# One-head attention: the local targets of a group are spread by TensorE into a PSUM bank and compared there by VectorE in four pieces, with three sum banks instead of four

### What is the reference?

```python
def _gat_conv(x, W, a_src, a_dst, b, src, dst, n):      # layer 0, one head
    xw = x @ W
    e = leaky_relu((xw @ a_src)[src] + (xw @ a_dst)[dst], 0.2)
    m = segment_max(e, dst, num_segments=n)
    ex = exp(e - m[dst])
    s = segment_sum(ex, dst, num_segments=n)
    alpha = ex / (s[dst] + 1e-16)
    return segment_sum(alpha[:, None] * xw[src], dst, num_segments=n) + b
...
h = maximum(_layernorm(x), 0); x = x + layer0(h, ...)   # GCN, then _gat_conv
h = maximum(_layernorm(x), 0); x = x + layer1(h, ...)   # gated messages
h = maximum(_layernorm(x), 0); x = x + layer2(h, ...)   # concatenated messages
h = maximum(_layernorm(x), 0); x = x + layer3(h, ...)   # attention with 8 heads
```

### What was edited?

For the one-head attention alone, the DMA now brings a group's local targets into one partition of `dloc_T`. TensorE multiplies a row of 128 ones with 512 of them at a time, which spreads them over the 128 partitions of PSUM bank 3; VectorE compares each such piece with the partition's number and writes a quarter of `onehot_T`. This is done four times a group, for group g+2, in the second half of the steps of group g, where the kernel before made `onehot_T` of group g+1 in one operation at the start of group g. Bank 3 is no longer a sum bank, so the sums go round three banks. The constants `ones_bf` (128 ones in one partition) and its wait are new and not shown.

```diff
@@ -23,7 +23,9 @@
 ROUND = 2 * GROUP
 STEPS = -(-(E // P + REAL_TILES) // ROUND) * ROUND
 ROUNDS = STEPS // ROUND
-SUM_BANKS = {1: (0, 1, 2, 3), HEADS: (0, 1, 3)}
+SUM_BANKS = {1: (0, 1, 2), HEADS: (0, 1, 3)}
+SPREAD_BANK = 3
+TURNS_OF_GROUP = {1: 4, HEADS: 1}
 RING = 3
 TURNS = ROUNDS // RING
 LEFT = ROUNDS - RING * TURNS
...
@@ -348,6 +351,7 @@
         eight |= {k: STEPS for k in ("mm", "added")}
         eight |= {k: ROUNDS for k in ("as_tr", "linked", "joined", "back", "turned", "small", "old", "rho", "rho_mm", "rescale",
                                       "own_col", "ad_sum")}
+        eight["turned"] = TURNS_OF_GROUP[1] * ROUNDS
         eight |= {k: 2 * ROUNDS for k in ("row_tr", "col_tr", "ad_mm", "ex")}
         eight |= {"scan": 4 * ROUNDS, "edge": 48 * ROUNDS, "dloc_in": 16 * ROUNDS, "parts": 1, "primed": 1}
         g4 = Phase("g4", g1, eight)
...
@@ -545,6 +549,11 @@
                 sp.wait_ge(*ph.at("primed", 1))
                 span = spans[:, 0:2 * 17 * heads].rearrange("p (a h k) -> p a h k", a=2, h=heads)
                 for g in range(ROUNDS):
+                    if heads == 1:
+                        if g > 0:
+                            sp.wait_ge(*ph.at("turned", 4 * g))
+                        sp.dma_start(dloc_T[0:1, :], dloc_rows[g * SG:(g + 1) * SG].rearrange("(o e) -> o e", o=1)
+                                     ).then_inc(ph("dloc_in"), 16)
                     if g > 0:
                         sp.wait_ge(*ph.at("scan", 4 * g))
                     sp.dma_start(reset_T[0:heads * ROUND, :],
...
@@ -552,10 +561,11 @@
                     for a in range(2):
                         sp.dma_start(span[:, a, :, 1 - a:17 - a], span_rows[a:a + 1, ROUND * g:ROUND * (g + 1)].unsqueeze(1)
                                      .broadcast_to([1, heads, ROUND])).then_inc(ph("edge"), 16)
-                    if g > 0:
-                        sp.wait_ge(*ph.at("turned", g))
-                    sp.dma_start(dloc_T, dloc_rows[g * SG:(g + 1) * SG].rearrange("(o e) -> o e", o=1)
-                                 .broadcast_to([P, SG])).then_inc(ph("dloc_in"), 16)
+                    if heads > 1:
+                        if g > 0:
+                            sp.wait_ge(*ph.at("turned", g))
+                        sp.dma_start(dloc_T, dloc_rows[g * SG:(g + 1) * SG].rearrange("(o e) -> o e", o=1)
+                                     .broadcast_to([P, SG])).then_inc(ph("dloc_in"), 16)
 
 
             with sp.Fori(0, EARLY // 2 - 1) as m:
...
@@ -1300,7 +1311,7 @@
 
                 def targets(g, tile_of, half, reused):
 
-                    pe.wait_ge(*ph.at("turned", g + 1))
+                    pe.wait_ge(*ph.at("turned", TURNS_OF_GROUP[heads] * (g + 1)))
                     if reused:
                         pe.wait_ge(*ph.at("ad_sum", g))
                     for k in range(GROUP):
...
@@ -1309,6 +1320,14 @@
                                                 start=True, stop=True)
                     done.then_inc(ph("ad_mm"), 1)
 
+                def spread_targets(g, q, very_first=False):
+
+                    pe.wait_ge(*ph.at("dloc_in", 16 * (g + 1)))
+                    if not very_first:
+                        pe.wait_ge(*ph.at("turned", 4 * g + q))
+                    nc.tensor.matmul(banks[SPREAD_BANK], ones_bf[:, :], dloc_T[0:1, q * 4 * P:(q + 1) * 4 * P],
+                                     start=True, stop=True).then_inc(ph("spread"), 1)
+
                 def tiles_of(g):
                     return step_values(mybir.EngineType.PE, 0, ROUND * g, ROUND, NT - 1)
 
...
@@ -1324,12 +1343,18 @@
 
                 pe.wait_ge(*ph.at("parts", 1))
                 sources(0, 0, 0, False)
+                if heads == 1:
+                    for q in range(4):
+                        spread_targets(0, q, q == 0)
                 end_rows(0)
                 tile_of = tiles_of(0)
                 for half in range(2):
                     targets(0, tile_of, half, False)
                 end_cols(0)
                 maxima(0)
+                if heads == 1:
+                    for q in range(4):
+                        spread_targets(1, q)
                 sources(1, 0, 1, True)
 
                 sums = SUM_BANKS[heads]
...
@@ -1364,6 +1389,8 @@
                                 end_cols(g + 1)
                             if k == 9:
                                 maxima(g + 1)
+                        if heads == 1 and after > 1 and k in (8, 10, 12, 14):
+                            spread_targets(g + 2, (k - 8) // 2)
                     if after == 1:
                         sources(g + 1, it + (b + 1) // RING, (b + 1) % RING, True)
                         end_rows(g + 1)
...
@@ -1834,15 +1861,18 @@
                     nc.vector.tensor_tensor_scan(fwd[0:n, :], reset_T[0:n, 0:P], banks[4][0:n, 0:P], LOW,
                                                  ALU.add, ALU.max).then_inc(ph("scan"), 1)
 
-                def step_backward(g, reused):
+                def target_onehots(g, q, reused):
+
+                    dve.wait_ge(*ph.at("spread", 4 * g + q + 1))
+                    if reused:
+                        dve.wait_ge(*ph.at("ad_mm", 2 * g))
+                    nc.vector.tensor_scalar(onehot_T[:, q * 4 * P:(q + 1) * 4 * P], banks[SPREAD_BANK], iota_col[:, 0:1], None,
+                                            ALU.is_equal).then_inc(ph("turned"), 1)
+
+                def step_backward():
 
                     nc.vector.tensor_tensor_scan(both[0:n, ::-1], reset_T[0:n, P:0:-1], banks[4][0:n, P - 1::-1], LOW,
                                                  ALU.add, ALU.max).then_inc(ph("scan"), 1)
-                    if heads == 1:
-                        dve.wait_ge(*ph.at("dloc_in", 16 * (g + 1)))
-                        if reused:
-                            dve.wait_ge(*ph.at("ad_mm", 2 * g))
-                        nc.vector.tensor_scalar(onehot_T, dloc_T, iota_col[:, 0:1], None, ALU.is_equal).then_inc(ph("turned"), 1)
 
                 def link_carry():
 
...
@@ -1971,7 +2001,10 @@
 
                 parts_of_nodes(ph, heads)
                 step_forward(0, False)
-                step_backward(0, False)
+                step_backward()
+                if heads == 1:
+                    for q in range(4):
+                        target_onehots(0, q, False)
                 link_ends(0)
                 link_scans()
                 link_out(0, False)
...
@@ -1985,6 +2018,8 @@
                 exponents(0)
                 old_exponent()
                 if heads == 1:
+                    for q in range(4):
+                        target_onehots(1, q, True)
                     for k in range(ROUND):
                         step_onehot(0, 0, k, False)
                 weights(0, 0, False)
...
@@ -2002,7 +2037,7 @@
                         step_forward(g + 1, True)
                     rescale(g, regs[0])
                     if after > 1:
-                        step_backward(g + 1, True)
+                        step_backward()
                     if heads > 1:
                         scale(b, 1)
                     made()
...
@@ -2037,12 +2072,14 @@
                                 exponents(g + 1)
                             if k == 14:
                                 old_exponent()
+                        if heads == 1 and after > 1 and k in (9, 11, 13, 15):
+                            target_onehots(g + 2, (k - 9) // 2, True)
                         if heads > 1 and k in (3, 7):
                             scale(b, 2 + k // 4)
                     if after == 1:
                         link_carry()
                         step_forward(g + 1, True)
-                        step_backward(g + 1, True)
+                        step_backward()
                         link_ends(g + 1)
                         link_scans()
                         link_out(g + 1, True)
```

More of the change, by code:

```diff
@@ L161, in gnn_four_layers @@
         iota_col = sb("iota_col", [P, 1])
+        ones_bf = sb("ones_bf", [1, P], BF16)
         srcI = sb("srcI", [P, STEPS], I32)
@@ L681, in _ @@
             pool.memset(ones[:, :], 1.0).then_inc(consts, 1)
+            pool.memset(ones_bf[:, :], 1.0).then_inc(consts, 1)
             pool.memset(b_gat[:, D:D + 1], 0.0).then_inc(consts, 1)
@@ L1148, in _ @@
         def _(pe):
-            pe.wait_ge(consts, 12)
+            pe.wait_ge(consts, 13)
             pe.wait_ge(spread_in, 1)
@@ L1571, in _ @@
                                            op0=ALU.mult, op1=ALU.add).then_inc(codes, 1)
-            dve.wait_ge(consts, 12)
+            dve.wait_ge(consts, 13)
             for a, distance in enumerate((-1.0, float(P - 1))):
```

### What does the profiler show before the change?

One profiled execution on the slowest core, in us unless ns is written; L12 is line 12 of the kernel. 1 busy time (PEld: TensorE's weight loads), 2 busy tenths in 40 slices (PEclk: granted clock), 3 DMA queues, 4 the chain that ended last, 5 costly groups with the idle time before them and its releaser, 6 DMA issues. The chain is left out here.

```text
span 3252.8 us, 53675 instructions
## 1 busy us (share of the span) xinstructions
PE 2406.0 (74%) x10212; PEld 1689.4 (52%) x10213; DVE 2220.7 (68%) x6595; ACT 1425.8 (44%) x2917; POOL 2174.3 (67%) x2266
## 2 busy tenths in 40 slices
PE   4799999836655663888888898888887637777761
PEld 3566666624443442666666676666665424444440
DVE  6666666546666677666666546777777558888888
ACT  4222222213333335566656455444444446555551
POOL 4677777467777764777777317777774277777755
PEclk9899999967878785999999999999999867776775
DMA  5555555544444452888888514444443144444441
GB/s 149 181 172 172 172 169 169 120 121 128 125 125 127 128 120 77 270 260 262 262 259 261 109 60 131 129 128 127 129 129 57 59 129 136 131 137 131 133 74 39
DMA packets 241356, 471.44 MB, mean 145 GB/s; under 512 B 51099, under 2 KB 151239, under 8 KB 241212
## 3 DMA queue, kind: packets, MB, share of 16 engines
q0 software_dynamic: 101248, 278.25, 32.0%
q1 hardware_dynamic: 139964, 191.78, 17.5%
HBM read 397.35 MB, written 72.48 MB: 144 GB/s over the span
## 5 line engine op out<-in xcount | busy, mean ns | idle before, releaser
L1722 DVE TENSOR_TENSOR acc<-acc,psum 128x256 f32 (+2 forms) x2080 | 875.5, 421 | 392.7 <-PE psum L1201 262.4
L1201 PE MATMUL psum<-G,onehot 128*128 128x256 f32 x2496 | 773.5, 405 | 149.1 <-DVE acc L1722 124.0
L1201 PEld LDWEIGHTS psum<-G,onehot 128*128 128x128 f32 x2496 | 429.5, 191 | 382.0 <-DVE acc L1722 281.3
L712 POOL DMA_INDIRECT G<-table_msg,srcI x416 | 395.7, 951 | 172.0 <-issue 88.6
L712 POOL DMA_INDIRECT G<-table_gcn,srcI x416 | 394.4, 948 | 166.0 <-issue 102.0
L712 POOL DMA_INDIRECT G<-table_gate,srcI x416 | 407.2, 979 | 146.4 <-issue 90.1
L1498 PE MATMUL psum<-Q,H 128*128 x832 | 215.3, 405 | 32.7 <-ACT H L1077 32.6
L924 ACT ACTIVATE HT<-HT 128x512 f32<-128x512 f32 x104 | 65.5, 630 | 369.4 <-DVE HT L1731 369.4
L1097 ACT ACTIVATE G<-G 128x1024 f32<-128x1024 f32 x104 | 109.9, 1057 | 268.0 <-DVE G L2209 268.0
L1233 PE MATMUL psum<-w_gate,HT 128*128 128x256 f32 x832 | 219.1, 386 | 0.0
L1355 PE MATMUL psum<-G,onehot 128*128 128x258 f32 (+1 forms) x576 | 211.5, 508 | 5.9 <-DVE acc L1722 2.4
(11 more groups left out here) (326 smaller groups left out, 4961.2 us busy)
## 6 DMA issues: line engine op xcount, KB each, us to landing
H<-gate_rows SPq DMA_DIRECT2D x416, 128.0 KB
gate_rows<-HT SPq DMA_DIRECT2D x52, 512.0 KB, 3.3
HT<-dloc_rows SPq DMA_DIRECT2D x52, 512.0 KB, 4.1
gate_rows<-Q SPq DMA_DIRECT2D x46, 512.0 KB, 3.6
H<-dloc_rows SPq DMA_DIRECT2D x26, 512.0 KB, 4.1
HT<-in_edge_attr SPq DMA_DIRECT2D x52, 128.0 KB
G<-table_gcn,srcI POOLq DMA_INDIRECT x416
G<-table_gate,srcI POOLq DMA_INDIRECT x416
```

The source lines that it names most:

```text
L712: pool.indirect_dma_start(out=places[b][:, k, 0:width], out_offset=None, in_=table, in_offset=bass.IndirectOffsetOnAxis(ap=srcI[:, step:st ...
L1201: nc.tensor.matmul(banks[4 + k % 2][:, 0:D], onehot[:, k, :], G[:, k, 0:D], start=True, stop=True).then_inc(ph("mm"), 1)
L1722: nc.vector.tensor_tensor(acc[:, bass.ds(reg, 1), 0:width], acc[:, bass.ds(reg, 1), 0:width], banks[sums_in[k % len(sums_in)]][:, 0:width] ...
```

### What were the times without the change?

| what | value |
|---|---|
| time, median of 3 runs | 3253.94 us |
| profiled execution: time, span in the trace | 3254.81 us, 3252.8 us |
| busy over the span: PE, PEld, DVE, ACT, POOL | 74%, 52%, 68%, 44%, 67% |
| busy from 850 to 950 us, inside the one-head attention: PE, PEld, DVE, ACT, POOL | 60.09, 40.99, 64.23, 34.65, 76.63 us |
| same stretch: granted clock of TensorE, share of the DMA engines | 0.76, 0.45 |
| groups in the one-head attention: first and last start of L1845 (26 of them) | 693.7 and 1221.9 us |

### Did it help?

The edit hardly moved the run time (+0.39%).

The kernel with the change took 3267.98 us (median of 5 runs, 3261.23 to 3271.49), the kernel before 3254.77 us (5 runs, 3251.57 to 3257.16): a ratio of 1.0039, with a 95% interval of 1.0024 to 1.0054. So it is about 13 us slower, where 17 us less were expected.

What follows compares the result with a forecast made beforehand. GpSimd's gathers were taken to bound the one-head attention: about 17 us should go with the comparison and broadcast, while 2 to 3 us more work a group fits VectorE's slack. Expected 3237 us, between 3229 and 3246 us.

Steps and rivals of the forecast that it cites:

- 17 us less: One-head attention gathers: removing the bf16 comparison from SBUF and the broadcast should take about 17 us off the time.
- the gathers set the pace before: One-head attention: GpSimd's gathers follow one another with 0.30 us between them, while VectorE stands idle 5.91 us a group.
- one comparison a group held them up: Gather beside the 2048-target bf16 comparison: 1.95 us instead of 0.94; that comparison or the broadcast delays GpSimd about 1 us.
- a second cause: The 512 KB broadcast, said to start when the comparison ends, as the alternative source of GpSimd's delay of about 1 us.
- The danger that the prediction named: Four PSUM comparisons delay GpSimd some 0.7 us each: 1.8 us more a group, 47 us in all, 3301 us; slower: 0.05.
- 2 to 3 us more in a group that has 5.9 us free: VectorE's and TensorE's added work a group, 2 to 3 us, should fit in 5.9 us free, less 0.7 us.
- Four short matmuls: TensorE's added spreads in each group, counted with some waiting for three banks within the 2 to 3 us more.
- The reserve: VectorE's idle time a group, 5.91 us, until TensorE, which has waited for gathers, goes on; added work matters only beyond it.
- the spreads of the first two groups: Before the first sum, targets are spread one piece at a time; this may cost a microsecond or two once, if anything.

### Why was the prediction wrong?

**Main cause.** TensorE could not spread the next 512 targets over the partitions before VectorE had compared the last 512, since there is one bank for them. The spread stood at the head of TensorE's queue, and the sums behind it waited with it; VectorE then waited for those sums. These waits, on top of the longer comparisons, raised a group's own work (the length of the 24th of 26 groups, which does not wait for gathers) from 15.41 to 20.51 us. That is above the 20.17 us in which the gathers of a group now come, by the mean group of a kernel, run on a second chip, in which they set the pace again. That kernel issues the second to fourth spread one step later, with no other difference. Its own work a group was 17.83 us and it took 3242.03 us, against 3262.04 us for the kernel before on that second chip: the loss of 0.4% became a gain of 0.6%.

**Right: the gathers set the pace before, and one comparison a group held them up.** The prediction said that a gather of 0.94 us takes 1 us longer beside the comparison of 2048 bf16 targets. In the trace of before, each of the 25 comparisons that had a gather beside it lengthened it, to between 1.24 and 1.96 us; after the change the longest gather took about 1.3 us. The three groups of gathers were busy 414.7 us before and 397.3 us after, 17.4 us less, which is the size forecast; with the spreads one step later the kernel was 20 us faster than the one before, on the second chip. The Trainium skill, "SBUF — State Buffer", section "Who interferes with whom", says that VectorE in a two-port mode, which a `tensor_scalar` can enter, and GpSimd contend for an SBUF port pair that they share, and that whichever issues first blocks the other. The lengthened gathers agree. A gather that blocked the comparison does not show: that took 0.71 to 0.72 us in every group, also in the 15 of 25 where the gather had begun first.

**Left open, and partly misread: the comparison or the broadcast.** The 512 KB broadcast of the targets was left open as a second cause, and said to start when the comparison ends. The trace of before (queue of SyncE) has it issued 9.4 us after the comparison began at 904.03 us, when the lengthened gather had long ended:

```profile
913.45 0.34 SPq L557 DMA_DIRECT2D HT<-dloc_rows  x1
```

With the comparison done as a `tensor_tensor` of 2.25 us and the broadcast untouched, the gather beside it, in the group from 899 us on, took 3.19 us and the kernel 3293.48 us, 31.4 us more than the kernel before on the same chip. So the comparison does it.

**Right: comparisons from PSUM leave GpSimd alone.** The danger that the prediction named was that these would hold up gathers too, at 47 us. They did not: from the first group's sums to the end of the phase, the 121 gathers with such a comparison beside them averaged 0.96 us, as did the 261 others.

**The step that failed: "2 to 3 us more in a group that has 5.9 us free".** VectorE's own part of this was sized well. Four comparisons keep it 0.67 us each and the old one 0.65 us, so 2.0 us more, and with three banks and four comparisons but one spread a group the own work was 17.89 us (17.83 us with all four spreads, three of them one step later). Three banks alone gave 15.84 us, 0.4 us more than four. What was left out is the alternation at the bank: 20.51 less 17.89 us, about 2.6 us more a group. "Four short matmuls" were priced by their length, 0.38 us, and not by what they wait for and what stands behind them in the queue. So the extra was 5.1 us, not 2 to 3.

**The reserve was not 5.9 us either.** VectorE waits 0.80 us (before) and 0.65 us (after) for the same matmul at the start of the 25th group, where no gathers are waited for, so some 0.7 us of the 5.9 us was never free. What a group could take on was 20.17 less 15.41 us, about 4.8 us, and 5.1 us is more. Besides, in five groups of the kernel after, each three groups from the last, VectorE stands 3.45 to 4.04 us at the first instruction of a group; in the one that begins at 907.67 us the matmul that it needs was done at about 904.3 us. These are the starts of the second to sixth turn of the loop over three groups. The wait of 5.4 to 6.2 us for the gathers before the change was long enough to hide such a stop. The forecast needed room for it and gave none.

**Where the 13 us come from.** Between the first and the 24th group's start, 18 groups take 20.55 us instead of 20.84 (5 us less; the 21.1 us worked out from the starts of L1845 take in a longer first and last step), and the five with the stop 23.57 us (14 us more). The 24th group, which waits for no gathers and so had its whole own work on the path already, costs 5.1 us. The first group starts 1.8 us later; with one spread a group, on the second chip, it started only 0.4 us earlier than that, so the spreads of the first two groups, which come one by one before it, hardly explain this, and the cause stays open. The last two groups cost 0.8 us. That is 16 us to the end of the phase; the rest of the program after it is 3 us shorter, for which no cause was looked for.

**Part of the 2.6 us is the clock, which fell behind these waits.** In the 24th group of the kernel after, VectorE stood 0.45, 0.65 and 1.44 us for sums behind a spread, 2.5 us together. TensorE's granted clock was 1.00 (2.4 GHz) at the first two of these waits and 0.50 (1.2 GHz) at the third, where two sums took 1.23 us; at 1.00 two had taken 0.70 us. So up to about 0.8 us of the 2.6 us, the third wait less the second, is an estimate of the clock's part there. In a group in the middle it fell earlier: it was 1.00 from 936 to 940 us, 0.70 on average from 940 to 944 us and 0.50 from 944 to 948.4 us, behind waits of TensorE of 1.19 and 0.78 us for the bank, and four sums took 2.02 us that take 1.14 us at 1.00. The clock's part is larger in such a group. With the spreads one step later it was still 0.98 from 951.3 to 955.3 us, where the sums of a group end. So that change took away the waits and the fall together; no run separates the two.

### What carries over to other kernels?

A small matmul that refills a single PSUM buffer costs what it waits for, and everything behind it in TensorE's queue pays as well: put it behind the work that the consumer needs before it can free the buffer, or give it two buffers (not tried here). Judge a reserve by a group that has no outside wait (here the 24th, 15.41 us of a pace of 20.84), add every new wait to that, and ask what else the reserve is already hiding, such as a stop at each turn of a loop.

### What did the runs show of the hardware?

A `tensor_tensor` of VectorE with both operands in SBUF held up the indirect gather of GpSimd: beside a comparison of 2.25 us a gather took 2.69 to 3.78 us instead of 0.95, in every group but the last, which has no gather beside it. The Trainium skill, "SBUF — State Buffer", section "Who interferes with whom", lets such an instruction contend only with a GpSimd instruction that reads SBUF, and takes it, as an inference, not to hold up the writing of descriptors. This gather takes its indices from SBUF, so that it was held up agrees with the first; the inference alone would have let it run. No run tells which part of the gather stood.

VectorE's stop at a new turn of the loop over three groups was 3.45 to 4.04 us, at each of the five jumps back to its start. The first of its six turns is entered without a jump back, and the groups behind the loop follow its last: there VectorE waited 0.66 us (778.77 us) and 0.65 us (1163.77 us), as in any other group. That the stop is the fetch of the loop's first instructions is argued only. The Trainium skill, "Runtime: NRT & Kernel Launch", section "Instruction fetch mechanics", says that a branch to a place outside the pages held makes the engine fetch them first; the place of the stops agrees with that, and no run here took the loop away.
